# Two middle norms: variance by a constant matrix on all partitions, values' input scaled on GpSimd

## The diff under test

The variance of both norms is formed by a 128x128 matrix of 1/256 (`mean_mat`, which the kernel before already fills), so that the result stands on all 128 partitions, with a token in each column; root and reciprocal act on 128x76. The spreads are gone. The first norm's linear layer is scaled straight from the accumulator, without a copy of it. For the second norm GpSimd multiplies the repeated tokens by the reciprocal before the values' matmul, where ScalarE copied them unscaled; the gather by `keysel` is gone. The column form of the second variance is kept for the exponent, later in TensorE's order. The centring of the output weights moves from VectorE to GpSimd.

```diff
+            def variance_everywhere(dst, sq):
+                for c in range(EC):
+                    last = mm(dst, mean_mat[:, :], sq(c), start=(c == 0), stop=(c == EC - 1))
+                return last
 ...  TensorE
-            variance(bank[6][0:T, 16:17], sq1, T).then_inc(ev["var1_done"], 1)
+            variance_everywhere(variance1, lambda c: sq1[:, c, :]).then_inc(ev["var1_done"], 1)
             turned_product(halves(bank[2]), wf, hc1T, js=(1,)).then_inc(ev["ffn_done"], 1)
-            wait("rstd1_ready")
-            wait("hb0_ready")
-            spread(bank[3][:, 0:TP], rstd1[0:T, :], ident[0:T, 0:TP]).then_inc(ev["r1b_done"], 1)
 ...
             wait("sq2_ready")
-            variance(bank[6][0:TH, 20:21], sq2, TH).then_inc(ev["var2_done"], 1)
-            turned_product(halves(bank[2]), wq1, hc2T, js=(1,)).then_inc(ev["q1_done"], 1)
-            wait("xn1_ready")
-            turned_product(halves(bank[3]), wk1, hc2T, js=(0,))
-            wait("rstd2_ready")
-            spread(bank[6][:, 32:32 + T], rstd2[0:TH, :], both).then_inc(ev["r2b_done"], 1)
-            turned_product(halves(bank[3]), wk1, hc2T, js=(1,)).then_inc(ev["k1_done"], 1)
+            variance_everywhere(variance2, lambda c: sq2[:, c, :]...[:, :, 0:S]).then_inc(ev["root2_in"], 1)
+            turned_product(halves(bank[2]), wq1, hc2T, js=(1,)).then_inc(ev["q1_done"], 1)
+            wait("hb0_ready")
+            turned_product(halves(bank[3]), wk1, hc2T, js=(0,))
+            turned_product(halves(bank[3]), wk1, hc2T, js=(1,)).then_inc(ev["k1_done"], 1)
+            wait("root2_ready")
+            variance(bank[6][0:TH, 20:21], sq2, TH).then_inc(ev["var2_done"], 1)
 ...
             wait("q1_copied")
-            wait("hc2_repeated")
-            values(0).then_inc(ev["v1_done"], 1)
+            wait("xn2_repeated")
+            values(0, (0,))
             scores(0).then_inc(ev["s1_done"], 1)
             scores(1).then_inc(ev["s1_done"], 1)
-            wait("keysel_ready")
-            for b in range(GB):
-                last = mm(value_scale[:, b:b + 1], keysel[0:TH, b, :, :]..., rstd2[0:TH, :], ...)
-            last.then_inc(ev["vscale_done"], 1)
-            wait("rmask_ready")
+            wait("xn2_repeated", EC)
+            values(0, (1,)).then_inc(ev["v1_done"], 1)
+            wait("std2_ready")
             values(1).then_inc(ev["v1_done"], 1)
 ...  ScalarE
-            fn(std1[0:T, :], bank[6][0:T, 16:17], ACT.Sqrt, bias=ln_eps[0:T, 0:1])
-            fn(ffn_sb[:, :, :], chunks(bank[2]), ACT.Copy)
+            fn(std1[:, :], variance1, ACT.Sqrt, bias=ln_eps[:, 0:1])
 ...
-            (two copies of hc2T into hc2T_rep, 128x228 each; std2; qT)
+            fn(root2[:, :], variance2, ACT.Sqrt, bias=ln_eps[:, 0:1]).then_inc(ev["root2_ready"], 1)
+            (qT; then std2)
             fn(junk[:, 0:1], still[:, 0:1], ACT.Exp)
-            fn(vscale[:, :], value_scale, ACT.Copy).then_inc(ev["vscale_ready"], 1)
-            fn(v1[:, :], value_rows[0], ACT.Copy, scale=vscale[:, 0:1]).then_inc(ev["v1_copied"], 1)
+            fn(v1[:, :], value_rows[0], ACT.Copy).then_inc(ev["v1_copied"], 1)
 ...  VectorE
-            nc.vector.reciprocal(rstd1[0:T, :], std1[0:T, :])
-            wait("r1b_done")
-            wait("ffn_copied")
-            step(tt(ffn_r[:, :, :], ffn_sb[:, :, :], over_chunks(bank[3][:, 0:T]), ALU.mult))
+            nc.vector.reciprocal(rstd1[:, :], std1[:, :])
+            wait("ffn_done")
+            step(tt(ffn_r[:, :, :], chunks(bank[2]), over_chunks(rstd1[:, :]), ALU.mult))
 ...
+            nc.vector.reciprocal(inv_root2[:, :], root2[:, :]).then_inc(ev["inv_root2_ready"], 1)
+            (rmask from inv_root2, then km, then the reciprocal rstd2 of the column std2)
-            (centring of wo1 by nm_o1, 128x256 twice)
 ...  GpSimd, behind its work on b1
+            for c in range(EC):
+                wait("hc2_ready", c + 1)
+                tt(xn2T_rep[:, c, :, :, :], hc2T[:, c, 0:T]...to_broadcast([P, GB, KT, S]), both, ALU.mult)
+            wait("nm_o1_ready")
+            for c in range(EC):
+                last = nc.gpsimd.tensor_scalar(wo1[:, c, :], wo1[:, c, :], nm_o1[:, c:c + 1], None, ALU.add)
+            last.then_inc(ev["wo1_ready"], 1)
             wait("v1_copied")
             tt(vb[:, 0, 0:full, 0:KT * D1], v1..., vmask..., ALU.mult)
```

More of the change, by code:

```diff
@@ L166, in tower_kernel @@
         ln_eps = sb("ln_eps", [P, 2])
-        std1 = sb("std1", [P, 1])
-        rstd1 = sb("rstd1", [P, 1])
-        ffn_sb = sb("ffn_sb", [P, EC, T])
+        std1 = sb("std1", [P, T])
+        rstd1 = sb("rstd1", [P, T])
         ffn_r = sb("ffn_r", [P, EC, T])
         sq2 = sb("sq2", [P, EC, P])
+        root2 = sb("root2", [P, T])
+        inv_root2 = sb("inv_root2", [P, T])
         std2 = sb("std2", [P, 1])
@@ L176, in tower_kernel @@
         rmask = sb("rmask", [P, HR, T])
-        hc2T_rep = sb("hc2T_rep", [P, EC, GB, KT, S])
-        keysel = sb("keysel", [P, GB, KT, S])
+        xn2T_rep = sb("xn2T_rep", [P, EC, GB, KT, S])
         qT = sb("qT", [P, EC, T])
@@ L183, in tower_kernel @@
         pT = sb("pT", [KR, KC, P])
-        vscale = sb("vscale", [KR, GB])
         v1 = sb("v1", [KR, E])
@@ L231, in tower_kernel @@
             prodv_dve prodv_pool at_done aT_copied sqv_ready ms_done ms_ready rms_wide_ready rmsb_done attn_ready
-            wo_done hc1_ready sq1_ready var1_done rstd1_ready r1b_done ffn_done ffn_copied
-            hc2_ready xn1_ready sq2_clear sq2_ready var2_done rstd2_ready r2b_done rmask_ready vscale_done vscale_ready
-            q1_done k1_done q1_copied hc2_repeated km_ready v1_done v1_copied vb0_ready vb1_ready vb_ones keysel_ready s1_done s1_sub p1_ready pt_done pt_act pt_dve
+            wo_done hc1_ready sq1_ready var1_done rstd1_ready ffn_done
+            hc2_ready xn1_ready sq2_clear sq2_ready var2_done rstd2_ready rmask_ready
+            q1_done k1_done q1_copied km_ready v1_done v1_copied vb0_ready vb1_ready vb_ones s1_done s1_sub p1_ready pt_done pt_act pt_dve
             pv_done on_ready ot_done ot_copied wo1_done hc3_ready sq3_ready var3_done var3_ready rstd3_ready
             r3b_done b1_ready logit_done oh_ready oh_rows_ready ohb_done ohb_ready unpicked_done b1_done up_b1_ready b1_tok_ready ohT_done ohT_ready xn3_ready xm_ready up_done ff_ready
-            mean_done xbo_ready y_done h3b_ready h3_turned h3_rows_ready y_ready key0_done query0_done key1_done query1_done eps_set std1_ready std2_ready std4_ready mean4_ready""".split()
+            mean_done xbo_ready y_done h3b_ready h3_turned h3_rows_ready y_ready key0_done query0_done key1_done query1_done eps_set std1_ready std2_ready std4_ready mean4_ready root2_in root2_ready inv_root2_ready xn2_repeated nm_o1_ready""".split()
         ev = {n: sem(n) for n in names}
@@ L245, in tower_kernel @@
         v0_psum = bank[2][0:T, 0:E]
+        variance1, variance2 = bank[6][:, HALF:HALF + T], bank[6][:, P + HALF:P + HALF + T]
         rms_out = bank[0][:, 0:TP], bank[2][:, 0:TP]
@@ L249, in tower_kernel @@
         value_rows = bank[2][0:KR, 0:E], bank[6][0:KR, E:2 * E]
-        value_scale = bank[2][0:KR, E:E + GB]
         y_out = [psum[0:T, 5 + c, 0:P] for c in range(EC)]
@@ L452, in _, with values @@
             wait("sq2_ready")
-            variance(bank[6][0:TH, 20:21], sq2, TH).then_inc(ev["var2_done"], 1)
-            turned_product(halves(bank[2]), wq1, hc2T, js=(1,)).then_inc(ev["q1_done"], 1)
-            wait("xn1_ready")
-            turned_product(halves(bank[3]), wk1, hc2T, js=(0,))
-            wait("rstd2_ready")
-            both = ident.rearrange("p (b k) -> p b k", b=GB)[0:TH, :, 0:S]
-            spread(bank[6][:, 32:32 + T], rstd2[0:TH, :], both).then_inc(ev["r2b_done"], 1)
-            turned_product(halves(bank[3]), wk1, hc2T, js=(1,)).then_inc(ev["k1_done"], 1)
-            def values(b):
-                for c in range(EC):
-                    keys = hc2T_rep[:, c, b, :, :].rearrange("p j k -> p (j k)")
+            variance_everywhere(variance2, lambda c: sq2[:, c, :].rearrange("p (b k) -> p b k", b=GB)[:, :, 0:S]).then_inc(ev["root2_in"], 1)
+            turned_product(halves(bank[2]), wq1, hc2T, js=(1,)).then_inc(ev["q1_done"], 1)
[3 more added lines that the diff above has]
+            wait("root2_ready")
+            variance(bank[6][0:TH, 20:21], sq2, TH).then_inc(ev["var2_done"], 1)
+            def values(b, chunks_=range(EC)):
+                for c in chunks_:
+                    keys = xn2T_rep[:, c, b, :, :].rearrange("p j k -> p (j k)")
                     last = mm(value_rows[b], keys, wv1[:, c, :], start=(c == 0), stop=(c == EC - 1))
@@ L481, in _ @@
             wait("q1_copied")
-            wait("hc2_repeated")
-            values(0).then_inc(ev["v1_done"], 1)
+            wait("xn2_repeated")
+            values(0, (0,))
             scores(0).then_inc(ev["s1_done"], 1)
             scores(1).then_inc(ev["s1_done"], 1)
-            wait("keysel_ready")
```

(59 more changed lines are left out.)

## What the kernel has to compute

```python
def _layernorm(x, axis=-1, eps=1e-05):
    m = jnp.mean(x, axis=axis, keepdims=True)
    v = jnp.var(x, axis=axis, keepdims=True)
    return (x - m) / jnp.sqrt(v + eps)
...
h = h + _L0_attn_ref(_layernorm(h), ...)      # attention with two softmaxes
h = h + _L0_ffn_ref(_layernorm(h), ...)       # middle norm 1: a linear layer, here folded into one matrix wf
h = h + _L1_attn_ref(_layernorm(h), ...)      # middle norm 2: q, k, v, 16 heads of 16, causal, output weights
h = h + _L1_ffn_ref(_layernorm(h), ...)       # router, four experts
```

## Where the time went without the edit

| | before |
|---|---|
| time, median of 3 runs | 62.9 us (62.5 to 63.33) |
| the profiled execution's own time | 63.14 us |
| its span on the slowest core | 61.3 us (eight cores 59.9 to 61.3) |
| granted TensorE clock of the cores | 0.988 to 1.0 |
| TensorE busy | 53.5 us, 87% of the span |
| VectorE, ScalarE, GpSimd busy | 27.3, 22.7, 12.7 us |
| share of the chain that ended last | PE 64%, DVE 14%, DMA 12%, ACT 2% |

### Profiler output for the unedited kernel

The page is one execution under the profiler, slowest core; times in us unless marked ns, Lnnn a source line. Parts: engine busy times, 40 slices in busy tenths (PEclk is TensorE's granted clock), DMA queues, the critical chain, the costliest instruction groups (busy, mean ns, idle before and its releaser), DMA issues.

```text
span 61.3 us, 1251 instructions; the slowest of 8 cores (59.9 to 61.3 us)
## 1 busy us (share of the span) xinstructions
PE 53.5 (87%) x480; PEld 47.2 (77%) x480; DVE 27.3 (45%) x97; ACT 22.7 (37%) x64; POOL 12.7 (21%) x37
## 2 busy tenths in 40 slices
PE   4999359898999799999999999999999999999400
PEld 3786339588896677879868869999999999999300
DVE  1000004949969624156979753689511511000650
ACT  2600000457479453337919233902610110132900
POOL 6920007639408960000004000300000000000000
PEclk9999999999999999999999999999999999999999
DMA  0799999998999999899951000000000000000001
GB/s 0 219 236 220 257 296 320 312 315 298 245 326 305 396 353 337 300 342 332 348 215 49 0 0 0 0 0 11 0 0 0 0 0 0 0 11 0 0 0 54
DMA packets 2550, 9.34 MB, mean 152 GB/s; under 512 B 452, under 2 KB 880, under 8 KB 1776
## 3 DMA queue, kind: packets, MB, share of 16 engines
q1 hardware_dynamic: 2480, 9.19, 48.1%
q10 hardware_dynamic: 64, 0.06, 0.3%
HBM read 9.17 MB, written 0.08 MB: 151 GB/s over the span
## 4 chain that ended last, share of the span: by engine, by line
PE 64%; DVE 14%; DMA 12%; ACT 2%; issue 2%; SPq 1%; DVEq 0%; ACTq 0%
PE psum L612 20%; DMA embed_sb<-in_embed 12%; PE psum L310 8%; PE psum L579 5%; PE psum L301 4%; PE psum L553 3%; PE psum L466 3%; PE psum L319 3%; PE psum L408 2%; DVE prod L838 2%; DVE psum L840 2%; PE psum L326 2%; PE psum L341 2%; PE psum L363 2%; SPq L267 1%
## 5 line engine op out<-in xcount | busy, mean ns | idle before, releaser
L612 PE MATMUL psum<-wide,w_sb 128*128 128x128 f32 (+1 forms) x112 | 14.6, 270 | 0.0
L612 PEld LDWEIGHTS psum<-wide,w_sb 128*128 128x128 f32 x112 | 14.0, 192 | 0.0
L301 PE MATMUL psum<-still 128*128 128x256 bf16 x50 | 8.2, 311 | 0.9 <-POOL still L1045 0.9
L301 PEld LDWEIGHTS psum<-still 128*128 128x128 bf16 x50 | 5.5, 115 | 2.0 <-POOL still L1045 0.9
L579 PE MATMUL psum<-wo_sb,wide 128*76 128x128 f32 x32 | 5.9, 274 | 0.0
L341 PE MATMUL psum<-embed_sb 128*76 128x128 f32 x24 | 3.2, 278 | 1.9 <-DMA embed_sb<-in_embed 1.9
L804 DVE BATCH_NORM_STATS2 stats<-psum 76x6 f32<-76x128 f32 x2 | 0.5, 295 | 8.8 <-PE psum L341 8.8
L341 PEld LDWEIGHTS psum<-embed_sb 128*76 128x76 f32 x24 | 2.6, 147 | 2.3 <-DMA embed_sb<-in_embed 2.3
L758 ACT ACTIVATE wide<-up_b 128x76 f32<-128x76 f32 x6 | 1.5, 264 | 7.0 <-DVE up_b L988 7.0
L988 DVE TENSOR_TENSOR up_b<-psum,b_tok 128x76 f32<-128x76 f32 x5 | 1.2, 238 | 6.4 <-PE psum L612 6.1
L669 ACT ACTIVATE hc0T<-psum 128x76 f32<-128x76 f32 x2 | 0.4, 233 | 9.0 <-PE psum L354 9.0
(11 more groups left out here) (198 smaller groups left out, 101.5 us busy)
## 6 DMA issues: line engine op xcount, KB each, us to landing
w_sb<-in_w SPq DMA_DIRECT2D x4, 1024.0 KB, 18.6
wl_sb<-in_wl SPq DMA_DIRECT2D x1, 1024.0 KB, 10.6
wo_sb<-in_wo SPq DMA_DIRECT2D x1, 1024.0 KB, 14.7
embed_sb<-in_embed SPq DMA_DIRECT2D x3, 332.0 KB, 6.0
wqkv_sb<-in_wqkv SPq DMA_DIRECT2D x3, 256.0 KB, 6.1
w_sb<-in_w SPq DMA_DIRECT2D x1, 640.0 KB, 8.3
const_sb<-in_const SPq DMA_DIRECT2D x1, 217.5 KB, 5.7
out<-y SPq DMA_DIRECT2D x1, 80.0 KB, 1.7
```

The lines of the kernel that those rows point to most:

```text
L301: mm(o, still[:, :].to_broadcast([P, P]), still[:, :].to_broadcast([P, WARM]), start=not started, stop=not started, skip_group_check=True)
L612: last = mm(o[:, 0:n], w1_sb[:, f, c * NX + e, :], xm[:, e, c, 0:n], start=(k == 0), stop=(k == NX * EC - 1), skip_group_check=True)
```

## On the chip

Slower: a run takes 1.5% more time than it did.

| | before | after |
|---|---|---|
| time, median of 6 runs each | 62.69 us | 63.76 us (63.15 to 64.11) |
| ratio to before, 95% interval | | 1.0154 (1.009 to 1.0218) |
| the profiled execution's own time | 63.14 us | 63.38 us |
| its span on the slowest core | 61.3 us | 61.5 us (60.8 to 61.5) |
| granted TensorE clock of the cores | 0.988 to 1.0 | 0.986 to 0.999 |

A forecast was written before the change was run, and what follows sets the result against it. TensorE's own order was taken to carry most of the chain from 24 to 36 us; 1.36 us removed, less 0.18 and 0.44 added, nets about 0.75, so 62.9 less 0.8 is 62.1 us, range 61.4 to 62.8.

The forecast's parts named there:

- What leaves TensorE's order: Both norms on TensorE: first spread 0.49 us, idle 0.20, second spread 0.18 and gather of values' scales 0.49 go; sum 1.36.
- What is added: Variance by the matrix on TensorE, 0.44 us each: 0.18 more in the first norm, the whole 0.44 new in the second.
- The net gain of 0.75 us: TensorE's products in both norms: 1.36 us removed, against 0.18 and 0.44 added, leaves about 0.75 us.
- the second reciprocal's end at 28.7: Second norm, a possible new wait: its reciprocal should stand at about 28.7 us.
- GpSimd's product comes in time: Second norm: two 128x228 products, about 0.6 us each, done by 29.9, before TensorE wants the second at about 30.8.
- The strongest way to slower: GpSimd's four new instructions run two and a half times as long, attention waits: 64.4 us; slower by over 2% 0.07.
- The exponents about 0.7 us earlier: Attention's softmax on ScalarE: exponent table loads later, yet exponents come some 0.7 us earlier than before, level with TensorE.
- the gain reaching the end: Behind the attention TensorE runs nearly without a gap, so the gain reaches the end: 62.9 less 0.8 is 62.1 us.
- TensorE's own order carries the chain: From 24 to 36 us TensorE carries most of the chain; work removed there is worth its length unless new waits appear.

## Afterwards

### Why the prediction was wrong

The main cause of the measured outcome is the widened reciprocal. With a variance on all partitions, VectorE's reciprocal in each norm acts on 128x76 instead of one column, and took 628 ns instead of 159 and 164. The first stands on the path itself; the second holds up GpSimd's product, for which the values wait. With copies of the same shape in their place (200 ns each, the norms then multiply by the root) the ratio to the kernel before went from 1.0154 to 0.9994: 1.6%, some 1.0 us, all of the loss. By the traces, with the first alone made short 0.42 us came back ahead of the attention's end, with the second too another 0.34.

- *What leaves TensorE's order: the first norm's spread 0.49 with 0.20 of idle time, a second spread 0.18, a gather 0.49.* These products did go. But the first norm, from its variance to the next product, took 2.48 us against 2.41 before. The path there runs through root, reciprocal, scaling and sum, and the reciprocal put back what the spread had taken. With the reciprocals short it was 2.05, 0.36 less than before where these terms had promised 0.51 for this norm (0.49 and 0.20, less 0.18 for the longer variance).
- *What is added: 0.44 us for each variance by the matrix.* Right in size: 0.49 and 0.42 us. In part that was luck: the row it was read from is a product that loads 76 columns as weights and streams 128 (form 128*76 128x128 in the trace), where the new product loads 128 and streams 76 (128*128 128x76).
- *The net gain of 0.75 us.* This is the step that failed. The sum priced TensorE's products and had no term for the same diff's reciprocals over 76 columns; two times 0.47 us were missing from it. The forecast put the second reciprocal's end at 28.7, 3.5 us behind the first norm's variance; it came at 4.58. The VectorE rows in the trace of before would have warned: 159 ns for one column, 204 for 8 and 220 for 9, a rise of about 6 to 8 ns for each column, which over 76 gives 0.6 to 0.7 us (an estimate from those three). The Trainium skill, "VectorE: DVE Perf Modes", section "First, the fixed hardware budget", says that VectorE makes a reciprocal by an iterated divide with a repeat count of 8. The trace fits that in so far as 128x76 took 628 ns where a copy of the same shape took 200; no run here shows the repeat itself.
- *GpSimd's product comes in time, its two halves about 0.6 us each.* They took 900 and 668 ns and came late: TensorE stood idle for 0.55 us ahead of the values. The lateness came mostly from the reciprocal ahead of them. With short reciprocals the product still took 909 and 666 ns and cost nothing: taking it off GpSimd then gave 1.0033 against 0.9994. With the long ones, taking it off gave 1.0112 against 1.0154, and 0.34 us in the chain.
- *The strongest way to slower: GpSimd at two and a half times the forecast, and the attention waiting for its product on the values.* The kernel did become slower, but not that way. GpSimd's centring took 0.92 us a piece instead of 0.65, yet its product on the values ended at 33.40 and the attention's second product began at 34.45.
- *The exponents about 0.7 us earlier, and the gain reaching the end.* They began 8.21 us behind the variance against 7.42 before, 0.79 later. And even with short reciprocals nothing was gained on the kernel before (0.9994). By the traces, what the second norm waits for is then the keys: their product ended 4.51 us behind the variance against 4.80 before, but VectorE began to scale them 0.54 us after that end instead of 0.10, so the scaling began at 5.05 against 4.90. Behind the scores the 0.49 us of the gather did go, but the change puts half of the first image's values there, and the values behind the scores grew from 0.96 to 1.48 us. TensorE's savings turned into waiting: with the 0.27 us of column variance left out too, it stood idle for the keys and the ratio was 0.9991. So "TensorE's own order carries the chain" held only for the kernel as it was. Why the keys start no earlier is open. Their product was not late: its semaphore was up within 0.02 us of its modelled end, and VectorE's wait for it was over soon after, 0.45 to 0.48 us before the scaling began. Neither GpSimd's rest nor leaving out the variance behind that product changed it.

### What to carry to other kernels

When a diff widens an operation's tile, price every operation that the wider tile passes through, and by its own rate per column: spreading a scale ahead of the reciprocal replaced products of 0.49 and 0.18 us on TensorE by reciprocals of 0.63 us over the whole row. An engine can hold most of the chain and still give back little when work is taken off it, because the next path is hardly shorter; read beforehand how early the other inputs of the next product can be there.

### What the runs showed of the hardware

- VectorE's reciprocal on f32: 158 ns for 76x1, 204 for 76x8, 219 for 128x9, 628 for 128x76. A copy of 128x76 took 200.
- GpSimd's two products of one shape, 128x228, took 900 and 668 ns on the slowest core. The first began 0.10 us after VectorE's mask with its two SBUF inputs, the second ran beside the scaling of the keys, which reads PSUM. The mask took 475 ns in either case, also with GpSimd at rest. The Trainium skill, "SBUF — State Buffer", section "Who interferes with whom", says that a VectorE instruction with two SBUF inputs contends with a GpSimd instruction that reads SBUF. The trace agrees: 0.37 us of the mask lay beside the first product, which was 0.23 longer than its twin, on every core alike (900 to 902 ns against 666 to 671), while GpSimd's two centrings behind them, both of 128x256, took 921 and 915. No run here keeps the mask away from the first product.
- VectorE paused ahead of the keys' scaling although all that it waited for was there. In the changed kernel and in all six runs, on every core, the scaling began 0.51 to 0.54 us after the modelled end of the keys' product and 0.45 to 0.48 us after VectorE's own wait for it was over, whether the mask, its other input, had ended 0.8 us before or 0.36. In the kernel before, these were 0.10 and 0.04 us. So the pause lies on VectorE's side, behind its wait; no run here tells what fills it.
